# Another order of GpSimd's queue, and one more product block for VectorE in a recommendation tower

## The chip, the cores and the metric

The kernel runs on one core of one Trainium2 chip. The metric is the device time of one execution in microseconds, as the median of several runs. The profile is of one execution, taken by the hardware profiler.

## The reference

2048 samples. For each, 32 embedding rows of 16 numbers are looked up in 32 tables; three layers of a compressed interaction network follow, and then a small perceptron with one output.

```python
e = jnp.stack([tbl_0[ids[:, 0]], ..., tbl_31[ids[:, 31]]], axis=1)      # (2048, 32, 16)
x0 = e; xk = x0; outs = []
for W in (W0, W1, W2):                                                  # (32, hk_1, 64)
    xk = relu(einsum('bmd,bhd,mhk->bkd', x0, xk, W))
    outs.append(sum(xk, axis=2))
h = concatenate([concatenate(outs, axis=1), dense_ctx], axis=1)         # (2048, 192 + 16)
h = maximum(h @ W_top1 + b_top1, 0.0)                                   # 208 -> 512
h = maximum(h @ W_top2 + b_top2, 0.0)                                   # 512 -> 256
y = h @ W_top3                                                          # 256 -> 1
```

All numbers are float32.

## The kernel before

**Tiling.** The samples are taken in 16 groups `g` of 128. The 16 coordinates of a group make four chunks of four coordinates, so a chunk has 4 x 128 = 512 columns; two chunks `c` = 0, 1 make a pair `p` = 0, 1. The first layer (called layer 0, or `l0`) is worked from symmetric products of x0 with itself. The second and third layers take 32 x 64 = 2048 products of a row of x0 and a row of xk for each column: 16 contraction tiles of 128 rows.

**Steps.** One step `s` is one layer (the second or the third) of one pair: `s = 4g` and `4g + 1` are the second layer's two pairs, `4g + 2` and `4g + 3` the third layer's. In a step, TensorE contracts 16 tiles for each of the two chunks (L414). The product tiles come in blocks of four: block `(s, j, c)` with `j` = 0 to 3 is one elementwise product of 128 x 2048 numbers, x0 rows times xk rows. So a step has eight blocks and a group has 32.

**Who makes the blocks.** VectorE makes most of them (L631), into `z`, a ring of seven buffers; its second operand is `xk` in PSUM. GpSimd makes the last block `(s, 3, 1)` of the steps in `POOL_STEPS`, into `zp`, a ring of three (L311); its operand is `xk_pool`, a copy in SBUF that ScalarE makes for it (L517). The last blocks of a group are called B (step 4g + 1), C (4g + 2), D (4g + 3) and A (step 4g + 4, the next group's first). In the kernel before GpSimd makes A and B in all groups, C in even groups and D in the last two. It also makes the four layer-0 products of the next group (L299, two for each pair, from `x0_b` and `rep`), and issues the 32 lookups of the group after next (L283, indirect DMAs). GpSimd works its queue in the order that `iteration(g)` writes out.

**Data.** TensorE transposes the looked-up rows (L359), ScalarE copies them to `x0_t` (L482), SyncE stores them to a DRAM scratch (L253) and loads them back as overlapping copies, `rep` (L204) and `x0_b` (L218). `x0_b` has five halves for the four halves of a group, so a load waits until the last product that reads the old half is made: for the half of the next group's second pair's layer 0 that product is C, block `(4g + 2, 3, 1)`. SyncE issues in a fixed order: the stores, `rep` and half of the first pair, `rep` of the second, then the other three halves.

**Other work.** ScalarE writes `xk` with Relu (L503, L509), takes each accumulated layer to `zs` (L525), and does the perceptron's activations (h of `mlp1` at L544). VectorE sums `zs` over coordinates (L658, three a group), and once a group adds the halves of these sums with three small additions on SBUF operands (L667, `add_chunks`; between the second layer's second step's blocks j = 2 and j = 3). TensorE runs its queue in the order: step 4g, transposes of group g + 1, step 4g + 1, `mlp1` of group g - 1, step 4g + 2, `mlp2`, layer 0 of the first pair of group g + 1, step 4g + 3, `mlp3`, layer 0 of the second pair. A contraction starts its last quarter when both blocks with j = 3 are there.

**Rooms.** VectorE may make a block when the one seven earlier has been used, GpSimd when the one three earlier has (`room`). The counts `dve_made` and `pool_made` (L127 to L149) give every wait its number and follow `POOL_STEPS` and the queue's order.

Of the kernel before, what the change touches and what calls it, by code (L numbers as in the profile page):

```python
# [12 lines left out]
B, M, D, H = 2048, 32, 16, 64  # L13
G = B // P
# [18 lines left out]

POOL_STEPS = [
    s for s in range(1, STEPS)
    if s % 4 in (0, 1) or (s % 4 == 2 and (s // 4) % 2 == 0) or (s % 4 == 3 and s // 4 >= G - 2)
]


# [5 lines left out]
def build(nc, dense_t, ids, tables, w0_a, w0_b, w0_squares, w1, w2, wt1, bt1, wt2, bt2, wt3, out):  # L45
    x0_dram = nc.dram_tensor("x0_scratch", [2, ROWS, PAIRS, 2, N], F32, kind="Internal").ap()
    ctx = ExitStack()
    with ctx:
# [91 lines left out]
                        z_count += 1  # L140
                        z_counts[s, j, c] = z_count
        for g in range(G):
            for what in ("B", 0, "C", 1, "D", "A"):
                if what in (0, 1):
                    for c in range(2):
                        if g + 1 < G:
                            pool_made[g + 1, what, "l0", c] = len(pool_made) + 1
                elif 4 * g + "-BCDA".index(what) in POOL_STEPS:
                    pool_made[4 * g + "-BCDA".index(what), 3, 1] = len(pool_made) + 1  # L149
# [13 lines left out]
        def block_at(b):  # L163

            if b in dve_made:
                return z[:, (dve_made[b] - 1) % ZR]
            return zp[:, (pool_made[b] - 1) % PR]

        def half_of(g, p, i):


            n = 4 * g + 2 * p + i
            return n % HALVES, n // HALVES + (0 if n % HALVES in (0, 2) else 1)

        def pool_copy(s):

            return POOL_STEPS.index(s) + 1
# [95 lines left out]
        @block.gpsimd  # L273
        def _(pool):
            def look_up(g, fields):
                if g == 0:
                    pool.wait_ge(idx_first, DMA)
                else:
                    pool.wait_ge(idx_rest, DMA)
                if g >= 2:  # L280
                    pool.wait_ge(x0_transposed, g - 1)
                for m in fields:
                    pool.indirect_dma_start(  # L283
                        out=looked_up[:, g % 2, m * D:(m + 1) * D], out_offset=None, in_=tables[m],
                        in_offset=bass.IndirectOffsetOnAxis(ap=idx[:, g, m:m + 1], axis=0),
                    ).then_inc(rows_looked_up[g % 2], DMA)

            def room(b):
                n = pool_made[b] - 1
                if n >= PR:  # L290
                    pool.wait_ge(blocks_used, pool_used[n - PR])

            def layer0(g, p):
                at, loads = half_of(g, p, 0)
                pool.wait_ge(rep_loaded[p], DMA * (g + 1))
                pool.wait_ge(x0b_loaded[at], T * DMA * loads)
                for c in range(2):
                    room((g, p, "l0", c))
                    nc.gpsimd.tensor_tensor(  # L299
                        block_at((g, p, "l0", c)), x0_b[:, at, :, c],  # L300
                        rep[:, p, c].unsqueeze(1).to_broadcast([P, T, N]), ALU.mult,
                    ).then_inc(zp_ready, 1)

            def last_block(s):
                if s not in POOL_STEPS:
                    return
                at, loads = half_of(s // 4, s % 2, 1)
                pool.wait_ge(x0b_loaded[at], T * DMA * loads)
                pool.wait_ge(xk_pool_ready, pool_copy(s))
                room((s, 3, 1))  # L310
                nc.gpsimd.tensor_tensor(  # L311
                    block_at((s, 3, 1)), x0_b[:, at, :, 1],
                    xk_pool[:, pool_copy(s) % 2].unsqueeze(1).to_broadcast([P, T, N]), ALU.mult,
                ).then_inc(zp_ready, 1)

            def iteration(g):
                lookups = g + 2 < G
                if g == 0:
                    last_block(4 * g + 1)
                if lookups:  # L320
                    look_up(g + 2, range(0, 8))
                if g > 0:
                    last_block(4 * g + 1)
                if lookups:
                    look_up(g + 2, range(8, 16))
                if g + 1 < G:
                    layer0(g + 1, 0)
                last_block(4 * g + 2)
                if lookups:
                    look_up(g + 2, range(16, 24))  # L330
                if g + 1 < G:
                    layer0(g + 1, 1)
                last_block(4 * g + 3)
                if lookups:
                    look_up(g + 2, range(24, 32))
                last_block(4 * g + 4)

            nc.gpsimd.memset(ident[:], 0.0).then_inc(ident_zero, 1)
            pool.wait_ge(ident_zero, 1)
            nc.gpsimd.affine_select(  # L340
                out=ident[:], in_=ident[:], compare_op=ALU.not_equal, fill=1.0, base=0,
                pattern=[[-1, P]], channel_multiplier=1,
            ).then_inc(ident_ready, 1)
            look_up(0, range(M))
            look_up(1, range(M))
            for g in range(G):
                iteration(g)
# [405 lines left out]
```

## Time and profile before

| | us |
|---|---|
| median of 3 runs | 1259.13 |
| lowest and highest run | 1256.8, 1263.88 |
| the profiled execution's own time | 1261.33 |
| its span, first to last instruction | 1259.5 |
| TensorE matmul busy | 1137.7 |
| VectorE busy | 1133.2 |
| GpSimd busy | 949.4 |
| ScalarE busy | 696.4 |

The span is what the trace covers; the own time is that of the same execution measured from outside. Busy time says how much of the span an engine had an instruction running. In the rows below, "idle before" is time for which an engine stood still, and the name behind the arrow is the instruction whose end let it go on. PE is TensorE, DVE VectorE, ACT ScalarE and POOL GpSimd.

### The profile page before, as it was taken

The page shows a single profiled execution, that of the slowest core. Times are in us where ns is not written, and L with a number is a line of the kernel's source. Part 1 is how long each engine was busy: PE and PEld are TensorE (multiplying, and loading weights), DVE is VectorE, ACT ScalarE, POOL GpSimd, SP SyncE. Part 2 cuts the span into 40 slices and gives each one's busy share as a digit, 9 for nine tenths or more (in the row PEclk, how much of TensorE's full clock was granted, in tenths as well). Part 3 has the DMA queues.
Part 4 walks back from the last instruction along what each step waited for, and adds up shares of the span by engine and source line. Part 5 has one row for each costly group of instructions (what it writes and reads, how often), then busy time and mean ns, then how long its engine had stood idle before and what let it go on. Part 6 is the DMA issues. An engine that isn't in the chain of part 4 may idle for free.

```text
span 1259.5 us, 14625 instructions
## 1 busy us (share of the span) xinstructions
PE 1137.7 (90%) x5376; PEld 420.0 (33%) x5376; DVE 1133.2 (90%) x574; ACT 696.4 (55%) x1221; POOL 949.4 (75%) x619
## 2 busy tenths in 40 slices
PE   0277899999999899999999999999999899998897
PEld 0022333333333333333333333333333333333234
DVE  0199799998999899999999999998999989998793
ACT  0055364657557564765566474565646575576461
POOL 7768888888887887888878888788888788826410
PEclk9989899999999999999999999999999999999897
DMA  3445435171544517154453617254361625435000
GB/s 90 159 169 188 138 122 203 41 235 55 188 138 137 187 52 231 49 189 135 145 181 95 227 25 223 86 188 138 92 233 38 217 76 188 138 129 189 1 1 1
DMA packets 64902, 167.36 MB, mean 133 GB/s; under 512 B 14304, under 2 KB 23280, under 8 KB 64832
## 3 DMA queue, kind: packets, MB, share of 16 engines
q1 hardware_dynamic: 47120, 157.74, 34.7%
q0 software_dynamic: 16384, 4.23, 5.7%
q10 hardware_dynamic: 1328, 4.47, 0.9%
q8 instruction: 43, 0.70, 0.2%
q14 instruction: 27, 0.22, 0.1%
HBM read 157.98 MB, written 8.40 MB: 132 GB/s over the span
## 4 chain that ended last, share of the span: by engine, by line
DVE 34%; PE 33%; issue 15%; POOL 11%; ACT 5%; DMA 2%; SPq 1%; ACTq 0%; DVEq 0%; POOLq 0%
DVE z L631 32%; PE acc L414 24%; POOL looked_up L283 5%; PE acc L389 5%; POOL zp L299 3%; POOL zp L311 3%; ACT xk L509 2%; DVE zvec L658 2%; PE stage L435 2%; PE acc L382 1%; DMA x_scratch<-x_t 1%; ACT xk_pool L517 1%; DMA x_b<-x_scratch 1%; ACT zs L525 1%; PE stage L359 0%
## 5 line engine op out<-in xcount | busy, mean ns | idle before, releaser
L631 DVE TENSOR_TENSOR z<-x_b,xk 128x2048 f32<-128x2048 f32 x471 | 1040.7, 2274 | 48.1 <-PE acc L414 45.2
L414 PE MATMUL acc<-z,w_cin 128*64 128x512 f32 x3768 | 910.3, 599 | 50.2 <-POOL zp L311 28.2
L283 POOL DMA_INDIRECT looked_up<-tbl,idx x512 | 489.3, 956 | 148.5 <-issue 143.0
L414 PEld LDWEIGHTS acc<-z,w_cin 128*64 128x64 f32 x3768 | 295.2, 138 | 632.4 <-issue 582.8
L503 ACT ACTIVATE xk<-acc 64x512 f32<-64x512 f32 x256 | 145.9, 570 | 356.0 <-DVE z L631 193.6
L509 ACT ACTIVATE xk<-acc 32x512 f32<-32x512 f32 x512 | 288.8, 564 | 95.6 <-DVE z L631 88.7
L299 POOL TENSOR_TENSOR zp<-x_b,rep 128x2048 f32<-128x2048 f32 x60 | 272.6, 4568 | 70.7 <-issue 48.6
L311 POOL TENSOR_TENSOR zp<-x_b,xk_pool 128x2048 f32<-128x2048 f32 x41 | 187.3, 4568 | 59.7 <-issue 29.4
L414 PE MATMUL acc<-zp,w_cin 128*64 128x512 f32 x328 | 159.3, 632 | 0.0
L525 ACT ACTIVATE zs<-acc 128x512 f32<-128x512 f32 x96 | 104.4, 1124 | 42.2 <-PE acc L414 33.6
L389 PE MATMUL acc<-zp,w_s 128*64 128x512 f32 x480 | 108.1, 592 | 0.0
L517 ACT ACTIVATE xk_pool<-acc 32x512 f32<-32x512 f32 x164 | 96.7, 590 | 2.4
L658 DVE TENSOR_REDUCE zvec<-zs 128x128 f32<-128x1024 f32 x48 | 57.8, 1205 | 7.8 <-ACT zs L525 7.8
L389 PEld LDWEIGHTS acc<-zp,w_s 128*64 128x64 f32 x480 | 34.6, 137 | 68.4 <-issue 68.4
L359 PE MATMUL stage<-ident,looked_up 128*128 128x128 f32 x64 | 12.3, 317 | 44.0 <-DMA looked_up<-tbl,idx 44.0
L414 PEld LDWEIGHTS acc<-zp,w_cin 128*64 128x64 f32 x328 | 46.8, 145 | 0.0
L642 DVE TENSOR_TENSOR z<-x_b,rep 128x1024 f32<-128x1024 f32 x4 | 4.9, 1225 | 44.2 <-DMA x_b<-x_scratch 44.2
L435 PE MATMUL stage<-h,wt_s 128*128 128x128 f32 x256 | 34.6, 291 | 10.7 <-ACT h L544 10.7
L435 PEld LDWEIGHTS stage<-h,wt_s 128*128 128x128 f32 x256 | 31.4, 200 | 23.8 <-ACT h L544 18.0
L482 ACT ACTIVATE x_t<-stage 128x512 f32<-128x512 f32 x16 | 9.7, 606 | 52.2 <-PE stage L359 52.2
L382 PE MATMUL acc<-sq,w_sq 128*64 128x512 f32 x128 | 35.3, 630 | 1.3 <-ACT sq L485 1.3
L667 DVE TENSOR_TENSOR mlp_in<-zvec,zcross 64x128 f32<-64x128 f32 x48 | 33.7, 703 | 1.4 <-ACT zcross L536 1.0
(24 smaller groups left out, 199.9 us busy)
## 6 DMA issues: line engine op xcount, KB each, us to landing
x_b<-x_scratch SPq DMA_DIRECT2D x248, 512.0 KB, 6.6
rep<-x_scratch SPq DMA_DIRECT2D x32, 512.0 KB, 7.2
looked_up<-tbl,idx POOLq DMA_INDIRECT x512
x_scratch<-x_t SPq DMA_DIRECT2D x31, 256.0 KB
x_b<-x_scratch ACTq DMA_DIRECT2D x8, 512.0 KB, 12.9
w_cin<-w SPq DMA_DIRECT2D x2, 512.0 KB, 4.7
wt_s<-wt SPq DMA_DIRECT2D x1, 512.0 KB, 6.1
wt_s<-wt SPq DMA_DIRECT2D x1, 256.0 KB, 5.8
```

Source lines behind the costliest of these rows:

```text
L283: pool.indirect_dma_start(out=looked_up[:, g % 2, m * D:(m + 1) * D], out_offset=None, in_=tables[m], in_offset=bass.IndirectOffsetOnAxis( ...
L299: nc.gpsimd.tensor_tensor(block_at((g, p, "l0", c)), x0_b[:, at, :, c], rep[:, p, c].unsqueeze(1).to_broadcast([P, T, N]), ALU.mult,).then ...
L311: nc.gpsimd.tensor_tensor(block_at((s, 3, 1)), x0_b[:, at, :, 1], xk_pool[:, pool_copy(s) % 2].unsqueeze(1).to_broadcast([P, T, N]), ALU.mult,
L389: last = nc.tensor.matmul(to[H * c:H * (c + 1)], w0_s[:, t], block_at((g, p, "l0", c))[:, t], start=False, stop=(t == T - 1))
L414: last = nc.tensor.matmul(to[H * c:H * (c + 1)], w_cin[:, layer - 1, k], block_at((s, j, c))[:, u], start=(k == 0), stop=(k == KT - 1))
L435: last = nc.tensor.matmul(stage[:, cols], wt2_s[:, k, cols], h1[:, k], start=(k == 0), stop=(k == F1 // P - 1))
L503: last = nc.scalar.activation(xk[first:first + H, c], src[H * c:H * (c + 1)], ACT.Relu)
L509: last = nc.scalar.activation(xk[32 * q:32 * q + 32, 2 + c], src[first:first + 32], ACT.Relu)
L517: last = nc.scalar.activation(xk_pool[32 * q:32 * q + 32, n % 2], src[first:first + 32], ACT.Relu)
L525: nc.scalar.activation(zs[:, :, DC * p:DC * (p + 1)].rearrange("p b q -> p q b"), acc[:, BANK[layer][p]].rearrange("p (q b) -> p q b", q=D ...
L631: nc.vector.tensor_tensor(block_at((s, j, c)), x0_b[:, at, :, c], xk[:, 2 * arr + c].unsqueeze(1).to_broadcast([P, T, N]), ALU.mult,).then ...
L658: nc.vector.tensor_reduce(zvec[:, layer], zs[:], AX.X, ALU.add).then_inc(zvec_ready, 1)
```

## The change

`POOL_STEPS` now holds C and D of the last two groups only, beside A and B of all. So the C blocks of groups 0, 2, 4, 6, 8, 10 and 12 are made by VectorE, and that of group 15 by GpSimd; C of the other groups stays where it was. GpSimd makes 35 last blocks in place of 41, VectorE 477 blocks of the kind of L631 in place of 471.

GpSimd's queue: in group 0 B goes behind the first eight lookups, as it was in the other groups. C goes ahead of the first pair's layer-0 products, which matters in groups 14 and 15, the only ones in which GpSimd still makes C. D goes behind the last eight lookups, which changes nothing, since the groups in which GpSimd makes D have no lookups.

```diff
 POOL_STEPS = [
     s for s in range(1, STEPS)
-    if s % 4 in (0, 1) or (s % 4 == 2 and (s // 4) % 2 == 0) or (s % 4 == 3 and s // 4 >= G - 2)
+    if s % 4 in (0, 1) or s // 4 >= G - 2
 ]
@@
         for g in range(G):
-            for what in ("B", 0, "C", 1, "D", "A"):
+            for what in ("B", "C", 0, 1, "D", "A"):
                 if what in (0, 1):
@@
             def iteration(g):
                 lookups = g + 2 < G
-                if g == 0:
-                    last_block(4 * g + 1)
                 if lookups:
                     look_up(g + 2, range(0, 8))
-                if g > 0:
-                    last_block(4 * g + 1)
+                last_block(4 * g + 1)
                 if lookups:
                     look_up(g + 2, range(8, 16))
+                last_block(4 * g + 2)
                 if g + 1 < G:
                     layer0(g + 1, 0)
-                last_block(4 * g + 2)
                 if lookups:
                     look_up(g + 2, range(16, 24))
                 if g + 1 < G:
                     layer0(g + 1, 1)
-                last_block(4 * g + 3)
                 if lookups:
                     look_up(g + 2, range(24, 32))
+                last_block(4 * g + 3)
                 last_block(4 * g + 4)
```

## Rows read from the trace of the kernel before

**Rows 1.** The page, part 1: busy time, share and instructions of the engines.
```profile
PE 1137.7 (90%) x5376; PEld 420.0 (33%) x5376; DVE 1133.2 (90%) x574; ACT 696.4 (55%) x1221; POOL 949.4 (75%) x619
```

**Rows 2.** Waits of TensorE: us in total, times, longest.
```profile
PE acc L414 <- POOL zp L311: 28.2, 7, 9.7
```

**Rows 3.** Windows over groups 7 and 8: length, then busy time of each engine.
```profile
596.30:669.10 72.80, 71.12 (x346) 26.15 (x344) 72.77 (x37) 42.20 (x75) 60.84 (x40) 1.00 0.43 142
669.10:740.10 71.00, 68.03 (x332) 24.96 (x328) 67.96 (x36) 44.37 (x78) 58.14 (x39) 1.00 0.47 145
```

**Rows 4.** Timeline of GpSimd: start, us, engine, line, idle before.
```profile
91.93 4.57 POOL L311 TENSOR_TENSOR zp<-x_b,xk_pool 128x2048 f32<-128x2048 f32 x1 [5.61 <-ACT xk_pool L517]
...
608.85 4.56 POOL L311 TENSOR_TENSOR zp<-x_b,xk_pool 128x2048 f32<-128x2048 f32 x1
...
644.85 9.09 POOL L299 TENSOR_TENSOR zp<-x_b,rep 128x2048 f32<-128x2048 f32 x2 [2.58 <-issue]
...
678.28 4.57 POOL L311 TENSOR_TENSOR zp<-x_b,xk_pool 128x2048 f32<-128x2048 f32 x1
...
695.21 9.10 POOL L299 TENSOR_TENSOR zp<-x_b,rep 128x2048 f32<-128x2048 f32 x2 [2.48 <-issue]
...
1156.11 9.08 POOL L299 TENSOR_TENSOR zp<-x_b,rep 128x2048 f32<-128x2048 f32 x2 [12.10 <-PE acc L389]
```

**Rows 5.** Timeline of TensorE.
```profile
639.90 2.05 PE L435 MATMUL stage<-h,wt_s 128*128 128x128 f32 x16 [1.01 <-ACT h L544]
...
678.93 0.75 PE L359 MATMUL stage<-ident,looked_up 128*128 128x128 f32 x4
...
708.97 0.61 PE L414 MATMUL acc<-z,w_cin 128*64 128x512 f32 x1 [2.97 <-POOL zp L311]
...
1144.15 0.79 PE L414 MATMUL acc<-z,w_cin 128*64 128x512 f32 x1 [3.60 <-DVE z L631]
...
1149.43 2.05 PE L435 MATMUL stage<-h,wt_s 128*128 128x128 f32 x16
...
1169.84 1.09 PE L414 MATMUL acc<-z,w_cin 128*64 128x512 f32 x1 [3.61 <-POOL zp L311]
```

**Rows 6.** Timeline of VectorE, groups 2 to 12.
```profile
288.77 17.67 DVE L631 TENSOR_TENSOR z<-x_b,xk 128x2048 f32<-128x2048 f32 x8 [4.51 <-PE acc L414]
...
610.71 3.47 DVE L667 TENSOR_TENSOR mlp_in<-zvec,zcross 64x128 f32<-64x128 f32 x3
...
617.44 26.45 DVE L631 TENSOR_TENSOR z<-x_b,xk 128x2048 f32<-128x2048 f32 x12
643.81 1.20 DVE L658 TENSOR_REDUCE zvec<-zs 128x128 f32<-128x1024 f32 x1
...
683.42 0.88 DVE L667 TENSOR_TENSOR mlp_in<-zvec,zcross 64x128 f32<-64x128 f32 x3
...
828.05 1.52 DVE L667 TENSOR_TENSOR mlp_in<-zvec,zcross 64x128 f32<-64x128 f32 x3
...
1012.97 17.67 DVE L631 TENSOR_TENSOR z<-x_b,xk 128x2048 f32<-128x2048 f32 x8 [3.67 <-PE acc L414]
```

**Rows 7.** The page, part 5: count, busy us, mean ns, idle before.
```profile
L667 DVE TENSOR_TENSOR mlp_in<-zvec,zcross 64x128 f32<-64x128 f32 x48 | 33.7, 703 | 1.4 <-ACT zcross L536 1.0
```

**Rows 8.** Timeline of VectorE, group 0 and the end of group 13.
```profile
135.73 2.29 DVE L631 TENSOR_TENSOR z<-x_b,xk 128x2048 f32<-128x2048 f32 x1 [2.73 <-PE acc L414]
143.46 17.67 DVE L631 TENSOR_TENSOR z<-x_b,xk 128x2048 f32<-128x2048 f32 x8 [5.44 <-PE acc L414]
161.05 1.21 DVE L658 TENSOR_REDUCE zvec<-zs 128x128 f32<-128x1024 f32 x1
...
1103.67 1.20 DVE L658 TENSOR_REDUCE zvec<-zs 128x128 f32<-128x1024 f32 x1
```

**Rows 9.** Timeline of ScalarE, group 14.
```profile
1145.79 1.14 ACT L544 ACTIVATE h<-stage,bt_s 128x128 f32<-128x128 f32 x4
```

## The prediction

> **What bounds the kernel now.** I read the shares of the page first, then the waits, then two neighbouring groups by windows, and last the timelines of VectorE, TensorE and GpSimd over them. The page says only that VectorE and TensorE are both busy for 90% of the span [rows 1]. The waits say who holds whom: seven times TensorE's contraction stands idle for a GpSimd product, 28.2 us in all, the longest time 9.7 us [rows 2].
>
> Two groups side by side tell more [rows 3]. Group 7, whose C block VectorE makes, takes 72.8 us (from the sum over coordinates at 596.30 to that at 669.11), and VectorE works 72.77 of them. Group 8, whose C block GpSimd makes, takes 71.0 us, and VectorE works 67.96. TensorE works 139.15 of the 143.8 us of both, 69.6 a group, at full clock. So the odd group is bound by VectorE, and the even one by a GpSimd block that comes late.
>
> Why C is late: GpSimd's queue has two layer-1 products right in front of it. In group 8 they start at 695.21 [rows 4], after their rows of x0 have landed, C follows at once, and TensorE starts the last quarter of its contraction at 708.97 after 2.97 us idle [rows 5]. VectorE, seven blocks ahead at most, then stands as well: the six even groups from 2 to 12 lose 4.5, 5.6, 2.7, 3.0, 3.7 and 3.7 us of it, 23.1 in all; the first and the last stand in [rows 6]. After a longer wait of TensorE, 3.61 us, the next matmul also takes 1.09 us instead of 0.61 [rows 5].
>
> Why the odd group needs 72.8 us of VectorE: the three small additions of add_chunks (L667) take 3.47 us at 610.71 and 0.88 at 683.42 [rows 6]. At 610.71 GpSimd is inside its B product, from 608.85 for 4.56 us, to 613.41; the additions end 0.8 us after it. At 683.42 B (678.28 for 4.57 us) ended 0.57 us before [rows 4]. The large products of VectorE, with one operand in PSUM, pay nothing under a GpSimd product: twelve take 26.4 us, 2.20 each, with two GpSimd products in that stretch [rows 6]. In the seven odd groups the additions take 3.47 to 4.29 us, 3.65 in the mean; in six of the seven even ones 0.87 to 0.94, and in group 10 1.52 [rows 6]. Over the whole kernel they take 33.7 us [rows 7].
>
> **The change part by part.** It issues no other DMA than before, and as many lookups.
>
> Seven C blocks (groups 0, 2, ... 12) go from GpSimd to VectorE, and the one of group 15 goes the other way. An even group's VectorE work becomes 67.96 + 2.20 = 70.16 us. The odd group gives the same from the other side: 72.80 less the 2.6 us of the collision is 70.2. TensorE's 69.6 us stay just under it. GpSimd keeps four times eight lookups, A, B and four layer-1 products a group. It loses 4.57 us in even groups, which lie on no path once C is away.
>
> Where the additions fall decides 2.6 us a group. The new queue, for every group below 14, is that of today's odd groups, so I follow what they do to the group after them. GpSimd's second pair of layer-1 products needs a half of x0 that SyncE may load only when C's product has read the old one. C on VectorE ends four blocks before the sum at 643.81, at 635.0, and the pair starts at 644.85, 9.85 us later (9.5 to 10.0 in six odd groups, 11.1 in group 9). Eight lookups, A, eight lookups and B follow without a gap, and B ends 38.0 us after that start, at 682.85. VectorE, without a pause, reaches the additions 48.4 us after C's end, at 683.42 [rows 4, 6]. So B is out of the way if the pair starts under 10.4 us after C. The pair can also be held by the queue: the first pair waits for the front of x0, 16.3 us after the transposes (678.93 to 695.21; 15.9 to 18.1 in twelve groups, mean 16.6) [rows 4, 5]. The transposes come 43.9 us after C of the group before, and first pair and eight lookups are 19.0 us: 79.2 us, against 70.2 + 9.9 = 80.1 by the load. Only a front over 17.7 us would push B into the additions, once in twelve. Mean excess: one in seven times 0.7 and one in twelve times 0.4, about 0.13 us a group. After an odd group today no VectorE pause has spoilt this pattern, and the change repeats it.
>
> Does TensorE have a wait left? After C it waits 1.0 us for ScalarE's h (mlp2 starts at 639.90, 4.9 us after C's end) [rows 5]. From there to C's quarter of the next group is 66.1 us of matmuls (639.90 to 708.97 less the 2.97 idle), so it arrives 0.8 us behind VectorE's C and absorbs 0.5 us of slack at the same place. The period is VectorE's.
>
> Group 0: VectorE loses its two pauses of 2.73 and 5.44 us and gains a block, so the sum at 161.05 comes 6.0 us earlier [rows 8]. Here B moves behind eight lookups. GpSimd was idle for 5.61 us before B at 91.93 [rows 4]; eight lookups take 9.9 us, so B starts near 96.5 and ends at 101.1, about 4 us before TensorE's quarter for it at 105.1. That costs nothing; if it did, 1 to 2 us once. The layer-1 pair comes 5 us sooner, which hides it further.
>
> Groups 1 to 13: the sums at 161.05 and 1103.67 are 942.6 us apart [rows 8]. Thirteen periods of 70.16 + 0.13 are 913.8. That is 28.8 us less. By parts: 23.1 of pauses and 19.4 of collisions (7 x 2.77) go, 13.2 for six blocks and 1.0 of small excesses come, which is 28.3; I keep the first.
>
> Groups 14 and 15: C now stands before the first pair. It is free when its ScalarE copy is there, at 1128.1, so it ends near 1132.7, and TensorE's 3.60 us wait at 1144.15 goes [rows 5]. TensorE would be ready for mlp2 at 1144.0, but ScalarE's h ends at 1146.93 (1145.79 and 1.14) [rows 9]; mlp2 moves from 1149.43 to 1147.0, a gain of 2.4. The next loss is D at 1169.84, 3.61 us and a quarter of 6.2 us (to 1176.06) instead of 3.4 [rows 5]. The queue held D: GpSimd stood 12.10 us before 1156.11 [rows 4] for a buffer that only the first pair's use frees. With C ahead, the first product of the second pair takes C's buffer near 1143.9; the second waits for the first pair's use near 1153.4, ends at 1158.0, and D at 1162.6, 1.2 us ahead of TensorE's quarter at 1163.8. So 6.4 us more, 8.8 together. C of group 15 on GpSimd takes 2.2 us off VectorE and adds 2.4 to ScalarE, both behind waits that end last elsewhere: nothing.
>
> **Sum:** 6.0 + 28.8 + 8.8 = 43.6 us. The span of 1259.5 becomes 1215.9. The profiled execution's own time is 1261.33, 2.2 above the median of 1259.13; from the one it gives 1217.7 and from the other 1215.5. I take 1216.
>
> **A rule weighed.** The rows show lookups of 0.94 to 0.98 us whether VectorE works or not, and eight of them in 9.9 us in both kinds of group. The Trainium skill ("SBUF — State Buffer", section "SBUF: two separate sides") warns that a GpSimd-issued DMA cannot get its descriptors written while VectorE holds the shared port in a two-port mode. By that rule each of the added blocks could hold the queue for its 2.27 us, which would push B into the additions and take back up to 2.3 us in each of seven groups, 16 us; by the rows nothing. The trace does not bear it out for these products, and I leave it at nothing.
>
> **Rivals.** *The additions still meet B* in all or many groups. For it: the margin is 0.6 us, and seven groups of 14 pay today. Against: in today's even groups the same order ahead of them clears it six times of seven. Price: periods of 72.8, so 13 x (72.5 - 72.8) gives back the whole middle and a little: 1259.1 - 6.0 - 8.8 + 3.9 = 1248. Half of them meeting gives about 1232. The Trainium skill states the mechanism on the same page and section: a VectorE operation with two SBUF inputs blocks for the whole of a GpSimd operation that reads SBUF, if that started first. By that rule this rival's price is B's remainder, as the rows have it.
>
> *Slower.* If fronts or loads came about 5 us later than today, B would start just as the additions do, and each group would pay the whole 4.57 us: a period of 74.7, 13 x 2.2 = 28.6 against 14.8 gained at the ends, 1273. It decides from a period of 73.7 upward. One odd group, 9, pays 4.29 us today; against it, GpSimd's load lies 3 us under the period, so it catches up.
>
> *No change*: GpSimd's blocks stay late although C is away, because another one (the second pair, whose first use is 7.7 us after it is made) becomes late and the pauses of 23.1 us return elsewhere. Then the blocks cost 13.2, ends and collisions give what they may: 1250 to 1260. In odd groups there is no such wait.
>
> *The tail gains less.* D's margin is 1.2 us. If D's wait stays, 6.4 us come back: 1222. This lies inside the forecast's own range.
>
> **How the numbers follow.** Forecast 0.74, own range 1209 to 1226 (below: 0.13 us a group less and a shorter tail, some 7 us; above: the tail's 6.4 and four collisions of 2.6). Additions meeting B often, 1227 to 1251: 0.15. No change: 0.06. Slower: 0.05. The range 1209 to 1238 holds the forecast and half of the collision case. A change under 0.5%, 6 us, can't be told from none here. Faster by more: 0.74 + 0.15 and a little of the third, 0.90; within: 0.05; slower: 0.05.
>
> **What the profile after would show.** VectorE's sums of a group 70.2 to 70.5 us apart in every group from 1 to 13, its share at 93%; L667 at 0.9 us each time, B ending just before; no wait of TensorE for a GpSimd product, or one at D of group 14; L667's total near 15 us instead of 33.7; the waits for ScalarE's h of 0.5 us each group. Wrong if L667 keeps 3.5 us in many groups, if TensorE waits for the layer-1 products, or if VectorE pauses in groups 1 to 13.

## The result, and the profile after

The changed kernel takes 1220.44 us (median of 4 runs, 1218.84 to 1221.69), the kernel before 1257.97 us over its four runs beside it. The ratio is 0.969, 95% interval 0.966 to 0.973: 3.1% faster. The forecast was 1216 us in a range of 1209 to 1238. The profiled execution took 1220.55 us, with a span of 1218.8.

Part 1 of the page of the changed kernel, busy time by engine, answers to [rows 1]:

```profile
span 1218.8 us, 14588 instructions
...
PE 1126.0 (92%) x5376; PEld 416.4 (34%) x5376; DVE 1127.6 (93%) x580; ACT 681.5 (56%) x1197; POOL 924.1 (76%) x613
```

VectorE has six more products and still less busy time: its small additions take 16.3 us in all where they took 33.7. TensorE's waits in the changed kernel (us in total, times, longest) answer to [rows 2]:

```profile
PE acc L411 <- DVE z L628: 11.2, 10, 5.9
PE stage L432 <- ACT h L541: 16.0, 16, 3.0
```

No wait for a GpSimd product (`zp`) is left. The waits for ScalarE's h come once in every group. The timeline of VectorE over the end of group 7 and over group 8 (start, us, engine, line) answers to [rows 6]:

```profile
621.15 1.21 DVE L655 TENSOR_REDUCE zvec<-zs 128x128 f32<-128x1024 f32 x1
622.28 24.25 DVE L628 TENSOR_TENSOR z<-x_b,xk 128x2048 f32<-128x2048 f32 x11
646.45 1.21 DVE L655 TENSOR_REDUCE zvec<-zs 128x128 f32<-128x1024 f32 x1
...
660.76 0.88 DVE L664 TENSOR_TENSOR mlp_in<-zvec,zcross 64x128 f32<-64x128 f32 x3
...
664.90 26.45 DVE L628 TENSOR_TENSOR z<-x_b,xk 128x2048 f32<-128x2048 f32 x12
691.27 1.20 DVE L655 TENSOR_REDUCE zvec<-zs 128x128 f32<-128x1024 f32 x1
...
716.57 1.20 DVE L655 TENSOR_REDUCE zvec<-zs 128x128 f32<-128x1024 f32 x1
```

From 646.45 to 716.57 is one group: 70.12 us, with VectorE busy throughout and its 12 products in one piece. GpSimd beside it, the second pair's layer-0 products, then B (it answers to [rows 4]):

```profile
622.70 9.10 POOL L299 TENSOR_TENSOR zp<-x_b,rep 128x2048 f32<-128x2048 f32 x2 [0.80 <-issue]
...
656.19 4.60 POOL L311 TENSOR_TENSOR zp<-x_b,xk_pool 128x2048 f32<-128x2048 f32 x1
```

B ends at 660.79, just as VectorE comes to the additions at 660.76. That is how thin the margin is. (The pairs of layer-0 products, L299, are what the prediction calls layer-1 products.) The worst group was 12. TensorE's timeline of the changed kernel, the transposes ahead of it:

```profile
867.10 0.75 PE L356 MATMUL stage<-ident,looked_up 128*128 128x128 f32 x4
```

GpSimd's timeline there, the first and the second layer-0 pair and then B:

```profile
886.13 9.11 POOL L299 TENSOR_TENSOR zp<-x_b,rep 128x2048 f32<-128x2048 f32 x2 [4.60 <-issue]
905.13 9.11 POOL L299 TENSOR_TENSOR zp<-x_b,rep 128x2048 f32<-128x2048 f32 x2
...
938.66 4.58 POOL L311 TENSOR_TENSOR zp<-x_b,xk_pool 128x2048 f32<-128x2048 f32 x1
```

VectorE's timeline, the additions:

```profile
941.70 2.31 DVE L664 TENSOR_TENSOR mlp_in<-zvec,zcross 64x128 f32<-64x128 f32 x3
```

The front of x0 (the time from the transposes to the first pair) took 19.0 us there, over the 17.7 at which the prediction saw B come too late. B ran to 943.24, and the additions took 2.31 us.

From group 1 to 13 the last sums of the groups are 70.11 to 71.55 us apart, where the prediction named 70.2 to 70.5, and VectorE has no pause over 0.3 us. Eight of the 13 are at 70.11 or 70.12.

**Where the 40.7 us of span went**, against [rows 6, 8]:

| from, to | before | after | gain |
|---|---|---|---|
| start to VectorE's sum at the end of group 0 | 161.05 | 154.85 | 6.2 |
| that to the same sum of group 13 | 942.62 | 914.20 | 28.4 |
| that to the end | 155.83 | 149.75 | 6.1 |

### The profile page after: what moved, and what is told of

Read it like the earlier page. It is cut to its first block, busy times and chain, and to the rows that moved or that the text cites. A ratio compares the mean times of both kernels' runs of the same rounds, so it can differ in the third digit from the quotient of the medians.

```text
span 1218.8 us, 14588 instructions
## 1 busy us (share of the span) xinstructions
PE 1126.0 (92%) x5376; PEld 416.4 (34%) x5376; DVE 1127.6 (93%) x580; ACT 681.5 (56%) x1197; POOL 924.1 (76%) x613
## 4 chain that ended last, share of the span: by engine, by line
DVE 63%; issue 15%; PE 14%; ACT 4%; POOL 2%; DMA 1%; DVEq 0%; SPq 0%; ACTq 0%
DVE z L628 59%; PE acc L411 9%; DVE zvec L655 3%; POOL looked_up L283 2%; PE acc L386 2%; ACT xk L506 2%; ACT xk_pool L514 1%; PE stage L432 1%; DVE mlp_in L664 1%; DMA x_b<-x_scratch 1%; PE acc L379 1%; ACT zs L522 1%; DVE z L645 0%; PE stage L356 0%; ACT h L541 0%
## 5 line engine op out<-in xcount | busy, mean ns | idle before, releaser
L628 DVE TENSOR_TENSOR z<-x_b,xk 128x2048 f32<-128x2048 f32 x477 | 1053.1, 2273 | 9.5 <-PE acc L411 6.7
L411 PE MATMUL acc<-z,w_cin 128*64 128x512 f32 x3816 | 894.9, 594 | 13.0 <-DVE z L628 11.2
L299 POOL TENSOR_TENSOR zp<-x_b,rep 128x2048 f32<-128x2048 f32 x60 | 273.0, 4573 | 54.1 <-issue 45.3
L311 POOL TENSOR_TENSOR zp<-x_b,xk_pool 128x2048 f32<-128x2048 f32 x35 | 160.3, 4580 | 59.7 <-ACT xk_pool L514 24.8
L411 PE MATMUL acc<-zp,w_cin 128*64 128x512 f32 x280 | 125.9, 592 | 0.0
L514 ACT ACTIVATE xk_pool<-acc 32x512 f32<-32x512 f32 x140 | 82.6, 590 | 2.1
L432 PEld LDWEIGHTS stage<-h,wt_s 128*128 128x128 f32 x256 | 33.5, 211 | 29.6 <-ACT h L541 29.6
L379 PE MATMUL acc<-sq,w_sq 128*64 128x512 f32 x128 | 36.2, 645 | 3.5 <-ACT zs L522 2.2
L411 PEld LDWEIGHTS acc<-zp,w_cin 128*64 128x64 f32 x280 | 38.4, 137 | 0.0
L422 PE MATMUL stage<-mlp_in,wt_s 128*128 128x128 f32 x128 | 27.4, 296 | 3.9 <-issue 3.9
```

What stands on the lines that cost most here:

```text
L299: nc.gpsimd.tensor_tensor(block_at((g, p, "l0", c)), x0_b[:, at, :, c], rep[:, p, c].unsqueeze(1).to_broadcast([P, T, N]), ALU.mult,).then ...
L311: nc.gpsimd.tensor_tensor(block_at((s, 3, 1)), x0_b[:, at, :, 1], xk_pool[:, pool_copy(s) % 2].unsqueeze(1).to_broadcast([P, T, N]), ALU.mult,
L411: last = nc.tensor.matmul(to[H * c:H * (c + 1)], w_cin[:, layer - 1, k], block_at((s, j, c))[:, u], start=(k == 0), stop=(k == KT - 1))
L432: last = nc.tensor.matmul(stage[:, cols], wt2_s[:, k, cols], h1[:, k], start=(k == 0), stop=(k == F1 // P - 1))
L514: last = nc.scalar.activation(xk_pool[32 * q:32 * q + 32, n % 2], src[first:first + 32], ACT.Relu)
L628: nc.vector.tensor_tensor(block_at((s, j, c)), x0_b[:, at, :, c], xk[:, 2 * arr + c].unsqueeze(1).to_broadcast([P, T, N]), ALU.mult,).then ...
```

## The experiments

The experiments ran at other times than the changed kernel. The kernel before read 1262.91 us beside the first four kernels and 1262.12 beside the second four, so kernels are compared by their ratio to it, or by pieces of their spans. The start alone differs by 2 us: VectorE's sum that ends group 0 lies at 154.85 us in the changed kernel and at 155.91 to 156.85 in four others that give VectorE the same work up to there. All of that lies ahead of VectorE's first sum over coordinates, at 102.05 to 104.05 us: from there to the end of group 0 it is 52.80 us in all five, and 58.95 in the kernel before.

**Only the list of steps.** GpSimd's queue keeps the old order.

```diff
-    if s % 4 in (0, 1) or (s % 4 == 2 and (s // 4) % 2 == 0) or (s % 4 == 3 and s // 4 >= G - 2)
+    if s % 4 in (0, 1) or s // 4 >= G - 2
```

> Only the list of GpSimd's steps is changed; its queue keeps the order of before. Theory (VectorE's period sets groups 1 to 13, the order matters only at the end): the sums of VectorE stay 70.1 to 70.4 us apart as in the changed kernel, and only groups 14 and 15 lose what they gained, the 3.6 us waits for C and for D of group 14 come back, 6 us in all: 1226 us. Rival (the order in the first group matters too, since GpSimd idles 5.6 us before B there): about 5 us more, 1231. Rival (the order does nothing): 1220.

Measured: 1230.28 us, ratio 0.975 (0.970 to 0.979), span 1227.9. That is between the theory and the first rival, and the trace has both. TensorE waits 3.00 and 3.62 us for C and D of group 14 again, and the piece from group 13's last sum to the end is 153.5 us, 3.8 more. And the order did matter in the first group. GpSimd's timeline of this kernel, the first B, then A and the next B:

```profile
94.18 4.57 POOL L311 TENSOR_TENSOR zp<-x_b,xk_pool 128x2048 f32<-128x2048 f32 x1 [7.15 <-ACT xk_pool L517]
...
156.63 4.57 POOL L311 TENSOR_TENSOR zp<-x_b,xk_pool 128x2048 f32<-128x2048 f32 x1
...
171.11 4.55 POOL L311 TENSOR_TENSOR zp<-x_b,xk_pool 128x2048 f32<-128x2048 f32 x1
```

VectorE's timeline, the additions of group 1:

```profile
171.16 5.28 DVE L667 TENSOR_TENSOR mlp_in<-zvec,zcross 64x128 f32<-64x128 f32 x3
```

With B ahead of the first lookups GpSimd idles 7.15 us before it (first row) and stays late until the next B, which starts 0.05 us before the additions and holds them for its whole length. In the changed kernel this B ended at 167.8, before the additions at 169.16. From group 2 on the periods are within 0.8 us of those of the changed kernel, and the largest difference is in group 12, where the changed kernel's additions met B.

**Only the order.** GpSimd still makes C in the even groups, ahead of the pair.

```diff
-    if s % 4 in (0, 1) or s // 4 >= G - 2
+    if s % 4 in (0, 1) or (s % 4 == 2 and (s // 4) % 2 == 0) or (s % 4 == 3 and s // 4 >= G - 2)
```

> Only GpSimd's queue is in the new order; it still makes C in the even groups, now ahead of the next group's first layer-0 pair. Theory: C's lateness was its place behind the pair, so TensorE's waits for C go although GpSimd makes it, and the even groups need 68 to 69.6 us. But the second pair now starts by the queue and not by the load behind C, so B ends about 4 us after VectorE reaches its small additions and costs them 3.8 us in odd groups: two groups take about 142 us (140.4 in the changed kernel, 145 before), sum 1230 us. Rival (it is VectorE making C that gains): waits for C stay, 1250 or more. Rival (no collision): two groups take 139.7, about 1214.

Measured: 1230.76 us, ratio 0.975 (0.971 to 0.980), span 1227.0. VectorE does not have to make C for the waits to go: TensorE has none for GpSimd here either. VectorE's timeline over the end of group 6 and group 7:

```profile
562.91 17.67 DVE L628 TENSOR_TENSOR z<-x_b,xk 128x2048 f32<-128x2048 f32 x8 [0.46 <-PE acc L411]
580.50 1.21 DVE L655 TENSOR_REDUCE zvec<-zs 128x128 f32<-128x1024 f32 x1
581.72 13.28 DVE L628 TENSOR_TENSOR z<-x_b,xk 128x2048 f32<-128x2048 f32 x6
594.91 4.00 DVE L664 TENSOR_TENSOR mlp_in<-zvec,zcross 64x128 f32<-64x128 f32 x3
```

The pause after C is 0.46 us instead of 2.67 to 5.58, but the additions of the odd groups take 4.0 us (5.7 in group 1): GpSimd's B runs from 593.57 for 4.57. Two groups take 141.8 us, an odd one 73.3 and an even one 68.5, close to the 142 of the theory. Groups 1 to 13 take 926.6 us: seven of the 13 are odd, and group 1 takes 1.6 us more than the other odd ones.

**B later**, behind ten lookups instead of eight.

```diff
-                    look_up(g + 2, range(0, 8))
+                    look_up(g + 2, range(0, 10))
...
-                    look_up(g + 2, range(8, 16))
+                    look_up(g + 2, range(10, 16))
```

> The changed kernel with ten lookups in place of eight ahead of B, six behind it: B ends 2.5 us later, all else alike. Theory (a small addition of VectorE on two SBUF operands waits for the end of a GpSimd product that is under way): the additions take about 2.9 us in nearly every group, the period goes from 70.3 to about 72.2 us, 13 groups, 25 us: 1245 us. Rival (they were slow in odd groups for another reason, such as their buffers): no change, 1220.

Measured: 1244.56 us, ratio 0.987 (0.982 to 0.991), span 1241.6. Only the place of one product in GpSimd's queue has moved by two lookups, and more than half of the change's gain is gone. GpSimd's timeline in group 8, B:

```profile
670.25 4.55 POOL L311 TENSOR_TENSOR zp<-x_b,xk_pool 128x2048 f32<-128x2048 f32 x1
```

VectorE's timeline, the additions of the same group:

```profile
671.69 3.89 DVE L664 TENSOR_TENSOR mlp_in<-zvec,zcross 64x128 f32<-64x128 f32 x3
```

B ends at 674.80, the additions at 675.58, 0.8 us later, as in the kernel before. In groups 1 to 13 they take 1.88 to 4.38 us, and these groups take 938.7 us, 24.5 more.

**B earlier**, behind six lookups (the same edit with 6).

> The changed kernel with six lookups ahead of B and ten behind it: B ends up to 2.5 us earlier. Theory: the additions never meet B, all take 0.9 us, the 2.7 us of excess over groups 1 to 13 go: 1218 us. Rival (B now waits for its ScalarE copy and holds the queue, or the later lookups delay the pair): 1222 or more.

Measured: 1216.84 us, ratio 0.964 (0.960 to 0.968), span 1215.7. All additions take 0.87 to 0.90 us, and groups 1 to 13 take 911.5 us, 2.7 less: 70.12 us a group, the bare sum of VectorE's work. The rest of the difference in span is not this edit's: the start is 1.4 us longer, and the end 1.8 shorter for TensorE's clock (see the last section).

**h first.** ScalarE makes h ahead of the GpSimd copy and of taking the accumulated layer. In `xk_tiles`, with the call in `iteration` removed:

```diff
+                if s % 4 == 3 and s > 3:
+                    h1_out(s // 4 - 1)
                 if s in POOL_STEPS:
                     n = pool_copy(s)
```

> The changed kernel; ScalarE makes the perceptron's h right after xk of step 4g + 3, ahead of the copy for GpSimd and of taking the sums, 1.1 us earlier in each group and 3.5 us earlier in groups 14 and 15. Theory (the part of the end that was missed is TensorE's slower clock after the waits of 3.0 and 2.44 us for h): both waits go and with them the two slow stretches, 3.0 + 1.6 + 2.4 + 1.6 = 8.6 us, nothing in groups 1 to 13 since VectorE sets their period: 1212 us. Rival (the slow stretch comes of something else than the wait, or VectorE takes over at the end): 3 to 5 us, 1216. Rival (the 0.6 us waits for h in the middle cost too): 1204.

Measured: 1212.86 us, ratio 0.962 (0.958 to 0.965), span 1211.1. The piece after group 13 is 142.6 us instead of 149.75: 7.1 less, where 8.6 was expected; another wait, of 1.19 us for ScalarE's taking of the layer, appears at L379. Three other kernels (only the order, B later, half a C block) have such waits too, at full clock, and take 146.9 us there, so about 4.3 of the 7.1 us are the waits and 2.8 the clock. The middle is 912.6, and its small excess lies in the additions of three groups. The waits for h of 0.6 us in the middle had cost nothing. The end of the changed kernel in TensorE's timeline:

```profile
1112.36 2.80 PE L432 MATMUL stage<-h,wt_s 128*128 128x128 f32 x16 [3.00 <-ACT h L541]
...
1184.95 3.63 PE L432 MATMUL stage<-h,wt_s 128*128 128x128 f32 x16 [2.44 <-ACT h L541]
```

Windows over and behind these two waits, TensorE alone (length, busy, granted clock, DMA share, GB/s):

```profile
1110.00:1115.00 5.00, 2.64 (x16) 0.85 0.52 177
1115.00:1120.00 5.00, 5.00 (x21) 0.81 0.88 304
1120.00:1125.00 5.00, 5.00 (x26) 1.00 0.01 4
...
1185.00:1190.00 5.00, 5.00 (x24) 0.66 0.01 3
```

The same two products with h first, timeline of TensorE:

```profile
1108.76 2.05 PE L432 MATMUL stage<-h,wt_s 128*128 128x128 f32 x16
...
1178.48 2.05 PE L432 MATMUL stage<-h,wt_s 128*128 128x128 f32 x16
```

And windows over them:

```profile
1104.00:1109.00 5.00, 5.00 (x26) 1.00 1.01 322
...
1180.00:1186.00 6.00, 6.00 (x31) 1.00 0.00 0
```

After its two waits the same 16 matmuls took 2.80 and 3.63 us instead of 2.05. The granted clock is 0.85 and 0.81 in the two windows around the first of them and 0.66 in the one behind the second, a mix of the levels 1.2 and 2.4 GHz, and back at 1.00 from 1120 on; without the waits it stays at 1.00. But the waits alone do not settle it. With only the order changed, the same wait is followed by full speed, in TensorE's timeline:

```profile
1123.38 2.05 PE L432 MATMUL stage<-h,wt_s 128*128 128x128 f32 x16 [2.98 <-ACT h L541]
```

**One more sum on VectorE** in each group.

```diff
+                if layer == 1:
+                    nc.vector.tensor_reduce(zvec[:, layer], zs[:], AX.X, ALU.add).then_inc(sum_made, 1)
+                    dve.wait_ge(sum_made, g + 1)
                 nc.vector.tensor_reduce(zvec[:, layer], zs[:], AX.X, ALU.add).then_inc(zvec_ready, 1)
```

> The changed kernel; VectorE makes the second layer's sum over coordinates twice, 1.13 us and a short wait of its own more in each group. Theory (VectorE sets the period of groups 1 to 13): 1.2 to 1.4 us in each of 14 groups come on top, 17 to 20 us, less what GpSimd's B gets out of the way of the additions: 1237 us. Rival (TensorE sets it, VectorE has slack): under 5 us, 1224.

Measured: 1236.27 us, ratio 0.980 (0.976 to 0.983), span 1234.4. From group to group the additions lie 71.36 us apart (599.89 to 671.25) where 70.12 had been: the 1.24 us show in full. B meets the additions in one group, 12, to speak of. VectorE has no slack in the middle groups.

**Half a C block on VectorE** in groups 0 to 13, so the third layer's first step is computed partly from old products.

```diff
+                n = T // 2 if s % 4 == 2 and (j, c) == (3, 1) else T
                 nc.vector.tensor_tensor(
-                    block_at((s, j, c)), x0_b[:, at, :, c],
+                    block_at((s, j, c))[:, 0:n], x0_b[:, at, 0:n, c],
```

> The changed kernel, but VectorE makes only half of the C block in groups 0 to 13; the other half holds old products, so the third layer's first step is not the reference's. VectorE has 1.1 us less to do a group, 69.0. Theory: TensorE's 69.6 us take over, so only 0.5 of the 1.1 us show, and VectorE, which now waits, meets B no more often: 13 x 0.5 = 6.5 us and the small excess, 1213. Rival (VectorE alone counts, TensorE has more slack than its matmuls say): 15 us, 1205. Rival (another wait sets the period): 1220.

Measured: 1209.04 us, ratio 0.959 (0.955 to 0.963), span 1207.3. The middle takes 905.4 us, 8.8 less, where the theory expected 6.5 and the rival about 15. The groups without a collision do not need TensorE's 69.6 us. Windows over groups 3 and 4 of this kernel (the additions of one group to those of the next; length, then busy time of each engine):

```profile
307.40:376.70 69.30, 69.30 (x340) 25.45 (x338) 69.27 (x38) 42.23 (x74) 58.04 (x39) 1.00 0.47 146
376.70:445.73 69.03, 69.03 (x338) 25.35 (x336) 69.00 (x37) 42.19 (x74) 56.01 (x38) 1.00 0.47 150
```

A group without a collision takes 69.03 us, all that VectorE has left to do. But the additions meet B in seven of 13 groups, for up to 3.12 us, 7.9 us more in sum than without. 13 x 69.03 + 7.9 = 905.3. Why they meet: in groups 1 to 4, where nothing holds it, TensorE starts `mlp2` at 195.89, 265.18, 334.47 and 403.76, 69.29 us apart, and so falls 0.26 us a group behind VectorE. The transposes go with it, and GpSimd's pairs wait for the front of x0 behind them, so B comes later against the additions from group to group. That this alone brings each of the seven meetings is argued, not shown.

**Both engines evened out.** C by GpSimd in even groups in the new order, B early, h first.

```diff
-    if s % 4 in (0, 1) or s // 4 >= G - 2
+    if s % 4 in (0, 1) or (s % 4 == 2 and (s // 4) % 2 == 0) or (s % 4 == 3 and s // 4 >= G - 2)
...
-                    look_up(g + 2, range(0, 8))
+                    look_up(g + 2, range(0, 4 if g % 2 else 6))
...
-                    look_up(g + 2, range(8, 16))
+                    look_up(g + 2, range(4 if g % 2 else 6, 16))
```

> GpSimd makes C in even groups again, in the new order; B goes behind six lookups in even groups and behind four in odd ones, so that it ends before VectorE's additions; h first as in the run above. VectorE's work is 138.1 us for two groups, TensorE's 139.2, GpSimd's 138.2 and its waits. Theory (all three nearly even, TensorE sets the period at 69.6): 6.5 us under the changed kernel with B early, and 8 at the end: 1203 us. Rival (GpSimd, with 1 us of slack in two groups, falls behind and its blocks come late): 1215 or more.

Measured: 1199.99 us, ratio 0.951 (0.948 to 0.954), span 1198.2, the fastest of all, where 1203 was expected: groups 1 to 13 take 901.0 us, 10.5 under the kernel with B early in place of 6.5. A window over two groups of it:

```profile
583.68:722.26 138.58, 138.58 (x674) 50.88 (x672) 138.13 (x72) 86.57 (x152) 120.10 (x78) 1.00 0.47 149
```

138.58 us for two groups, 69.29 each, with TensorE busy in all of it and VectorE in all but 0.45. The additions take 0.87 to 0.95 us throughout.

Neither C of group 15 nor B of group 0 was put back alone. What they do is read from kernels that differ in more: the order-only kernel has C of group 15 on VectorE and the kernel with B later has it on GpSimd, and both take 146.9 us from group 13's last sum to the end; B of group 0 is seen in the list-only kernel.

## Why the prediction was right, and where it missed

**VectorE bounds the middle, TensorE just behind: shown.** Sums 70.12 us apart against 70.16 foreseen; the doubled sum shows in full. TensorE's own need was put at 69.6 us a group; the kernel with both engines evened out ran at 69.29, so that term was 0.3 too large. It changed nothing in this forecast, but the last two experiments came out faster than their theories, as it would have them.

**C's lateness: shown, and it has two cures.** The place behind the pair made C late. Moving C to VectorE costs 2.20 us of the binding engine; moving it ahead of the pair costs none. The second cure alone gave 0.975, since it ran the additions into B.

**The additions and B: shown from both sides**, by B later (24.5 us more, 25 expected) and B earlier (2.7 less, 2.7 expected). In every kernel here, wherever B was under way when the additions began and outlasted their start by more than 0.1 us, they end 0.78 us after B, as in group 7 before and in group 8 with B later; only in group 1 with the order alone, where B began 0.7 us after them, is it 0.5. The Trainium skill ("SBUF — State Buffer", section "Who interferes with whom") says that VectorE and GpSimd share a pair of ports as an exclusive lock, and that a VectorE instruction with two SBUF inputs contends with a GpSimd instruction that reads SBUF; by that rule the additions end a fixed time after B does, and the traces agree, with those 0.78 us. The runs show that B's place decides; that it is the ports rests on the skill.

The expected excess was 0.13 us a group, measured 0.21 (2.7 us in 13 groups). More than half of it, 1.4 us, is group 12, whose front of x0 took 19.0 us, above the 18.1 of the earlier trace. Most of the rest is in groups 2 and 10: by the prediction's own reckoning the second pair started 11.2 and 10.9 us after C's end, over the 10.4 that it allowed. It had taken 11.1 once in seven groups and 9.5 to 10.0 in the others; in the changed kernel the 13 starts lie at 9.0 to 11.9, so the spread was put too small.

**The other rule weighed**, that added VectorE work would hold up GpSimd's lookups: not borne out. From one pair's start to B is 33.5 us in group 8 after (622.70 to 656.19) and 33.4 before (644.85 to 678.28). The rule speaks of a two-port mode of VectorE, and no run here shows whether these products use one; what is measured is that they did not hold the queue.

**Group 0: right in size (6.2 for 6.0), incomplete in words.** The prediction said that B's move behind eight lookups "costs nothing" and hides the pair further. It is worth 4.4 us: without it the next B would have met the additions in group 1. The sum had this gain in it only because it took the pattern without collisions as given from group 1 on, so for group 1 its figure was right by luck.

**The end: the step that missed, in its size.** "8.8 together" came out as 6.1. Both waits for a GpSimd block went as foreseen, and mlp2 gained the 2.4 us. What the sum lacked is TensorE's clock after the two waits for h that stay. It had priced slow matmuls only for the waits that go. In the changed kernel's profiled execution the contraction of step 59 started 1.6 us late for it and that of step 63 another 1.6 us. In three of the experiments (only the order, B later, half a C block) the waits for h at the end, of 1.85 to 2.98 us, were followed by full clock, and from group 13 to the end took 146.9 us each, against 147.0 by the prediction's sum (155.8 less 8.8). The Trainium skill ("TensorE: Matmul & The Clock Gate", section "What's actually happening") puts the clock down to how busy the engine has lately been; by that rule a wait can bring a slow stretch behind it, and the traces agree that it can, but what decides it after waits of equal length stays open.

**The rest of the 4.4 us** between 1216 and 1220.44 is no mechanism. The span came out 2.9 us longer than the sum's 1215.9, nearly all of it the clock. The other part is where 1216 was taken, near what the median of before gives; the profiled execution after lies at its median, so its own time, 1.8 above the span, was the better guide. One slip in the prediction did not matter: the upper end of its own range, 1226, is less than its terms give, 1216 + 6.4 + 4 x 2.6 = 1233.

**Rivals.** *Additions still meet B*: once badly in 13 groups (2.31 us), and for 1.55 and 1.36 us in two more. *Slower*, *no change*: no sign; no other GpSimd block became late. *D's wait stays*: it did not.

## What to carry to other kernels

Where a short operation of one engine can be held by a long one of another, as VectorE's additions were by GpSimd's B, the place of the long one in its queue sets the length of the short one. Read the durations of an instruction that should always take the same time, and for the long ones look at what the other engine runs. A block that comes late need not go to another engine: first look at what stands ahead of it in its queue. And where three engines are within 2% of each other, count each wait against the engine that binds: of the 16 us of waits for h, those of 0.6 to 1.0 us in the middle cost nothing, and taking away the longer two at the end gave 7.1, clock included.

## What the hardware showed unexpectedly

A wait of TensorE of 2.44 us was followed by 16 matmuls at 3.63 us in one kernel, 3.47 in another (B earlier), and 2.05 in the kernel before and in five others; one of about 3.0 us by 2.80 and 3.60 in two kernels and 2.05 in three. So the price of such a wait differs by up to 1.6 us between kernels whose code is the same there, which is as much as many an edit gives. Comparing the ends of two kernels from one profile each would have shown a gain or a loss of 3 us that is not theirs.
